# All projections, the turned shift and stage 6's product in two row tiles of TensorE

## The edit

Each projection is made in two steps. In the first the lower 64 rows of the contraction go to one PSUM bank and the upper 64 rows to the other; in the second they change banks and add to what is there, after a semaphore that says that the first step is done. Other work stands between the steps. The turned shift goes in two row tiles, each half of its columns to a bank of its own. Stage 6's product goes in two row tiles, as those of stages 0 to 5, and is finished by two additions a half. The matmuls that only keep the array busy go in pairs of row tiles too, and there are 6 calls' worth of them in the order instead of 16. The orders of all engines are new; GpSimd's has 36 attn_lo, 33 attn_hi and 5 v_hi where it had 38, 30 and 7, VectorE's 12 attn_lo where it had 10, ScalarE's 15 attn_hi and 3 v_hi where it had 18 and 1.

```diff
@@ -26,12 +26,17 @@
+LOWER, UPPER = slice(0, 64), slice(64, 128)
...
-WHOLE = (6, 7)
+WHOLE = (7,)
...
@@ the orders of all engines are written anew; of TensorE's, the part around stage 3's projections @@
-V.2.0.0 ET.1.7.1 ET.1.6.2 PH.1.2 E.3.4.0 ET.1.4.1 PH.1.3 E.3.1.2 PH.1.1 E.3.3.1 PV.1.2 E.3.7.0 PV.1.0 E.3.2.2 PV.1.3
...
+PV.1.2 E.3.6.1 ET.1.6.0 PV.1.3 QX.4.0.2 E.3.7.0 QK.4.0.2 ET.2.1.1 PV.1.0 VX.2.0.0 ET.2.0.1 ET.2.2.2 V.2.0.0 E.3.1.1
...
@@ and VectorE's end @@
-max.7.4 finish.5.1 v32.7.0 rows.7.1 lo.6.3 lo.6.4 finish.6.0 finish.6.1 lo.7.1 lo.7.3 lo.7.6 lo.7.4 finish.7.0
-finish.7.1
+max.7.1 max.7.3 lo.6.1 finish.6.0 rows.7.1 v32.7.0 lo.6.4 v_lo.7.0 finish.6.1 lo.7.2 lo.7.6 lo.7.5 lo.7.1 lo.7.4
+finish.7.0 finish.7.1
@@ -293,6 +300,11 @@
 
             return added_rows[h] if added(s, h) else shift_rows[s % 2][0:2 * len(tiles_of(s, h))]
 
+        def shift_in_banks(s, h):
+
+            rows = P if added(s, h) else 2 * len(tiles_of(s, h))
+            return ring_tile("shift", s, h)[0:rows].rearrange("r (b q) -> r b q", b=2)[:, :, 0:64]
+
         @block.sync
         def _(sp):
             sp.dma_start(weights[:], weights_in).then_inc(weights_loaded, 16)
@@ -552,13 +564,12 @@
                                         op=ALU.max, negate=True).then_inc(max_made, 1)
 
             def shift_to_rows(s, h):
-                rows = P if added(s, h) else 2 * len(tiles_of(s, h))
                 dve.wait_ge(shift_mm, nth_shift[s, h])
                 if not added(s, h):
                     for r, g in [use[1:3] for use in DVE_USES if use[0] == "rows" and not added(*use[1:3])]:
                         if r in (s, s - 2) and nth_rows[r, g] < nth_rows[s, h]:
                             dve.wait_ge(shift_placed[r][g], 32)
-                nc.vector.tensor_copy(rows_of(s, h)[:], ring_tile("shift", s, h)[0:rows, 0:P]
+                nc.vector.tensor_copy(rows_of(s, h)[:].rearrange("r (b q) -> r b q", b=2), shift_in_banks(s, h)
                                       ).then_inc(shift_in_rows, 1)
 
             def finish(s, h):
@@ -613,28 +624,39 @@
                         nc.tensor.matmul(ring_tile("raw", 0, n)[:, part], weights[:, n * P:(n + 1) * P],
                                          x_all[:, 0, part], start=True, stop=True).then_inc(made, 1)
 
-            def project_qk(s):
-                to = ring_tile("QK", s, 0)
+            def change_banks(step):
+                return ((LOWER, step), (UPPER, 1 - step))
+
+            def project_qk(s, step):
+                to = ring_tile("QX", s, 0)
                 weight = weights[:, LAYER0 * P:(LAYER0 + 1) * P] if layer(s) == 0 else late[:, LAYER1]
-                x_ready(s)
-                if s == B:
-                    pe.wait_ge(late_loaded, 16)
-                wait_for_ring(pe, "QK", s, 0)
-                for h in range(2):
+                if step == 0:
+                    x_ready(s)
+                    if s == B:
+                        pe.wait_ge(late_loaded, 16)
+                    wait_for_ring(pe, "QX", s, 0)
+                else:
+                    pe.wait_ge(qk_first_mm, nth_qk[s, 0])
+                for rows, h in change_banks(step):
                     part = slice(h * HALF, (h + 1) * HALF)
-                    last = nc.tensor.matmul(to[:, part], weight, x_all[:, s, part], start=True, stop=True)
-                last.then_inc(qk_mm, 1)
-
-            def project_v(s):
-                to = ring_tile("V", s, 0)
-                if s == 0:
-                    pe.wait_ge(late_loaded, 16)
-                x_ready(s)
-                wait_for_ring(pe, "V", s, 0)
-                for j in range(TILES):
-                    last = nc.tensor.matmul(to[:, j * C:(j + 1) * C], x_all[:, s, j * P:(j + 1) * P],
-                                            late[:, WV + layer(s), :], start=True, stop=True)
-                last.then_inc(v_mm, 1)
+                    last = nc.tensor.matmul(to[:, part], weight[rows], x_all[rows, s, part], start=step == 0, stop=step == 1)
+                last.then_inc(qk_mm if step else qk_first_mm, 1)
+
+            def project_v(s, step):
+                to = ring_tile("VX", s, 0)
+                if step == 0:
+                    if s == 0:
+                        pe.wait_ge(late_loaded, 16)
+                    x_ready(s)
+                    wait_for_ring(pe, "VX", s, 0)
+                else:
+                    pe.wait_ge(v_first_mm, nth_v[s, 0])
+                for j in range(SLOTS):
+                    for rows, h in change_banks(step):
+                        chunk = slice((SLOTS * h + j) * P, (SLOTS * h + j + 1) * P)
+                        last = nc.tensor.matmul(to[:, chunk], x_all[rows, s, chunk], late[rows, WV + layer(s)],
+                                                start=step == 0 and j == 0, stop=step == 1 and j == SLOTS - 1)
+                last.then_inc(v_mm if step else v_first_mm, 1)
 
             def energies(s, i):
                 to, rows = ring_tile("E", s, i), slice(i * P, (i + 1) * P)
@@ -657,8 +679,10 @@
                 pe.wait_ge(shift_cut, nth_parts[s, h])
                 parts = added_parts[h][:].rearrange("p a c -> p (a c)") if added(s, h) else (
                     parts_of(s, h))
-                to = ring_tile("shift", s, h)[0:P if added(s, h) else 2 * len(tiles_of(s, h)), 0:P]
-                nc.tensor.matmul(to, parts, units[:, IDENTITY], start=True, stop=True).then_inc(shift_mm, 1)
+                to = shift_in_banks(s, h)
+                for n, rows in enumerate((LOWER, UPPER)):
+                    last = nc.tensor.matmul(to[:, n], parts[rows], units[rows, IDENTITY, rows], start=True, stop=True)
+                last.then_inc(shift_mm, 1)
 
             def energies_transposed(s, k):
                 q_over_k, k_over_q = qk_of(s)
@@ -729,7 +753,8 @@
 
             def keep_warm(count):
                 for _n in range(count):
-                    nc.tensor.matmul(out_psum[:, HALF:N], zeros[:, 0:P], zeros[:], start=True, stop=True)
+                    nc.tensor.matmul(out_psum[:, 0:HALF], zeros[0:64, 0:P], zeros[0:64], start=True, stop=True)
+                    nc.tensor.matmul(out_psum[:, HALF:N], zeros[64:128, 0:P], zeros[64:128], start=True, stop=True)
 
             pe.wait_ge(zeros_made, 1)
             keep_warm(WARM_UP)
@@ -742,10 +767,10 @@
                     times_v_high(s, i)
                 elif what == "PV":
                     times_v(s, i)
-                elif what == "V":
-                    project_v(s)
-                elif what == "QK":
-                    project_qk(s)
+                elif what in ("VX", "V"):
+                    project_v(s, what == "V")
+                elif what in ("QX", "QK"):
+                    project_qk(s, what == "QK")
                 elif what == "raw":
                     if i == 0:
                         project_raw()
```

More of the change, by code:

```diff
@@ L46 @@
 PE_ORDER = """
[L47 to L51, removed]
@@ L52 @@
-V.2.0.0 ET.1.7.1 ET.1.6.2 PH.1.2 E.3.4.0 ET.1.4.1 PH.1.3 E.3.1.2 PH.1.1 E.3.3.1 PV.1.2 E.3.7.0 PV.1.0 E.3.2.2 PV.1.3
[L53 to L66, removed]
+raw.0.0.0 raw.0.1.1 E.0.4.2 QX.1.0.0 E.0.6.1 QK.1.0.0 E.0.0.2 warm.0.2 E.0.3.0 E.0.2.1 E.0.1.2 warm.0.2 E.0.7.0
@@ new lines @@
+E.0.5.1 VX.0.0.2 V.0.0.2 E.1.5.0 QX.2.0.1 warm.0.1 shift.0.0.2 QK.2.0.1 ET.0.1.2 ET.0.3.0 warm.0.1 ET.0.2.2
+shift.0.1.1 ET.0.0.0 E.1.1.1 VX.1.0.2 E.1.2.0 V.1.0.2 PH.0.2 ET.0.6.1 E.1.7.2 ET.0.5.0 E.1.6.1 E.1.0.0 E.1.4.2
+E.1.3.1 PH.0.3 E.2.6.0 PH.0.1 E.2.5.2 PV.0.1 E.2.1.1 PV.0.0 shift.1.1.0 E.2.3.2 ET.0.4.0 PV.0.3 E.2.0.1 PV.0.2
+QX.3.0.0 ET.0.7.2 QK.3.0.0 ET.1.2.1 PH.0.6 ET.1.1.2 PV.0.6 ET.1.3.1 PV.0.7 ET.1.0.2 E.2.7.0 ET.1.7.1 PH.0.5 E.2.2.2
+PH.0.4 E.2.4.1 PV.0.5 PV.0.4 ET.1.4.0 ET.1.5.2 E.3.4.0 PH.1.1 E.3.3.1 PH.1.2 E.3.0.2 PH.1.3 PV.1.1 shift.2.1.0
@@ new lines @@
+PV.1.2 E.3.6.1 ET.1.6.0 PV.1.3 QX.4.0.2 E.3.7.0 QK.4.0.2 ET.2.1.1 PV.1.0 VX.2.0.0 ET.2.0.1 ET.2.2.2 V.2.0.0 E.3.1.1
+PH.1.5 ET.2.4.2 PH.1.4 E.3.5.0 PV.1.5 ET.2.3.2 PH.1.6 E.3.2.1 PV.1.4 PV.1.6 E.4.5.2 PV.1.7 VX.3.0.0 E.4.0.1 ET.2.6.2
+V.3.0.0 PH.2.2 shift.3.1.2 PH.2.1 E.4.2.0 E.4.3.1 ET.2.7.2 PV.2.0 ET.2.5.2 PV.2.2 PH.2.3 E.4.4.1 PV.2.1 ET.3.2.0
+PV.2.3 QX.5.0.2 ET.3.1.0 QK.5.0.2 ET.3.0.1 PH.2.6 ET.3.3.0 PH.2.4 E.4.1.1 PV.2.6 ET.3.6.0 PV.2.4 E.4.7.2 PH.2.5
+E.4.6.0 PV.2.7 PV.2.5 VX.4.0.1 ET.3.5.2 E.5.6.0 V.4.0.1 PH.3.1 ET.3.7.2 PH.3.2 E.5.2.1 ET.3.4.0 PV.3.1 PH.3.3
@@ new lines @@
+shift.4.1.2 E.5.1.0 PV.3.3 PV.3.2 E.5.4.2 E.5.0.1 PV.3.0 QX.6.0.0 ET.4.1.2 QK.6.0.0 ET.4.2.1 PH.3.6 ET.4.3.2 PH.3.5
+ET.4.5.1 PV.3.5 E.5.5.2 PH.3.4 E.5.7.0 PV.3.6 PV.3.4 E.5.3.1 PV.3.7 VX.5.0.2 ET.4.4.0 ET.4.0.1 V.5.0.2 PH.4.3
+ET.4.6.0 E.6.0.1 PV.4.0 shift.5.1.0 PH.4.1 E.6.1.2 ET.4.7.1 PV.4.3 E.6.5.0 PH.4.2 E.6.3.1 PV.4.2 PV.4.1 QX.7.0.2
+ET.5.1.0 QK.7.0.2 ET.5.3.1 PH.4.6 ET.5.2.0 PH.4.4 PV.4.6 E.6.7.1 ET.5.6.0 E.6.4.2 PV.4.7 E.6.6.0 PH.4.5 E.6.2.1
+PV.4.4 PV.4.5 VX.6.0.2 ET.5.5.0 V.6.0.2 ET.5.4.1 PH.5.1 ET.5.0.0 PH.5.3 E.7.6.2 shift.6.1.1 PV.5.3 E.7.0.0 PH.5.2
@@ new lines @@
```

(49 more changed lines are left out.)

## The computation

```python
for each layer, image b:                      # x: 4 x 128 x 1024
    q = Wq @ x + bq;  k = Wk @ x + bk         # 16 x 1024
    v = Wv @ x + bv                           # 128 x 1024
    attn = softmax(q.T @ k, axis=-1)          # 1024 x 1024
    x = gamma * (v @ attn.T) + x
```

## The kernel as it stood

| what | before |
|---|---|
| median of 3 runs | 198.1 us (197.54 to 198.36) |
| profiled execution, its time and its span | 197.3 us, 195.5 us |
| VectorE, ScalarE, GpSimd busy | 144.8, 157.2, 160.6 us |
| granted TensorE clock | 1.0 of full |
| attn_lo on GpSimd (38) and VectorE (10), mean of one | 2489 ns, 2019 ns |
| attn_hi on GpSimd (30), v_hi in the chain | 1094 ns, about 0.8 us |

### One profiled run, no edit

The page is one execution under the profiler, slowest core; times in us unless marked ns, Lnnn a source line. Parts: engine busy times, 40 slices in busy tenths (PEclk is TensorE's granted clock), DMA queues, the critical chain, the costliest instruction groups (busy, mean ns, idle before and its releaser), DMA issues.

```text
span 195.5 us, 3150 instructions
## 1 busy us (share of the span) xinstructions
PE 183.0 (94%) x1117; PEld 120.8 (62%) x1119; DVE 144.8 (74%) x134; ACT 157.2 (80%) x224; POOL 160.6 (82%) x122
## 2 busy tenths in 40 slices
PE   7899999989999999998989999999999999979973
PEld 2336357554688557585854786855875876645650
DVE  0358887998798894898776996889778983555932
ACT  2256899998999979999998789988979997968400
POOL 2358144999989999999999699999998969986970
PEclk9999999999999999999999999999999999999999
DMA  6910802200130004013000130001410101002002
GB/s 177 344 70 0 215 3 43 66 0 7 29 80 0 5 5 107 0 33 81 0 3 0 27 84 5 3 0 56 109 57 3 54 0 57 3 8 99 0 0 107
DMA packets 3869, 9.48 MB, mean 49 GB/s; under 512 B 544, under 2 KB 912, under 8 KB 3856
## 3 DMA queue, kind: packets, MB, share of 16 engines
q1 hardware_dynamic: 3856, 9.30, 16.2%
HBM read 2.89 MB, written 2.10 MB: 25 GB/s over the span
## 4 chain that ended last, share of the span: by engine, by line
POOL 41%; PE 31%; DVE 12%; issue 9%; ACT 6%; POOLq 0%; DVEq 0%; ACTq 0%
POOL attn_lo L352 26%; PE out_psum L698 8%; POOL attn_hi L347 7%; DVE attn_lo L546 6%; PE ring L649 5%; POOL v_lo L364 5%; DVE neg_max L551 4%; PE out_psum L696 4%; ACT ring L460 4%; PE ring L625 3%; PE out_psum L732 3%; PE ring L673 3%; PE ring L635 2%; PE ring L613 2%; ACT attn L472 1%
## 5 line engine op out<-in xcount | busy, mean ns | idle before, releaser
L352 POOL TENSOR_TENSOR attn_lo<-attn,attn_hi 128x1024 fp32r<-128x1024 f32 x38 | 94.1, 2489 | 6.4 <-ACT attn_hi L478 5.8
L551 DVE TENSOR_REDUCE neg_max<-ring 128x1 f32<-128x1024 f32 x64 | 76.1, 1221 | 15.1 <-PE ring L651 14.4
L460 ACT ACTIVATE ring<-ring,neg_max 128x1024 f32<-128x1024 f32 x64 | 69.6, 1088 | 11.7 <-DVE neg_max L551 11.2
L472 ACT ACTIVATE attn<-ring 128x1024 f32<-128x1024 f32 x64 | 63.2, 1025 | 8.2 <-PE ring L675 5.6
L347 POOL TENSOR_SCALAR attn_hi<-attn 128x1024 fp32r<-128x1024 f32 x30 | 32.5, 1094 | 5.9 <-ACT attn L472 5.3
L673 PE MATMUL ring<-qk,qk_swapped 64*128 64x512 f32 x64 | 26.6, 453 | 1.2 <-ACT attn L472 0.4
L649 PE MATMUL ring<-qk_swapped,qk 64*128 64x512 f32 x56 | 25.5, 456 | 1.7 <-ACT attn L472 0.7
L675 PE MATMUL ring<-qk_swapped,qk 64*128 64x512 f32 x64 | 27.0, 459 | 0.0
L651 PE MATMUL ring<-qk,qk_swapped 64*128 64x512 f32 x56 | 25.8, 461 | 0.0
L698 PE MATMUL out_psum<-attn_hi,v_hi 64*128 64x512 f32 x72 | 22.6, 393 | 0.3 <-POOL attn_hi L347 0.3
L699 PE MATMUL out_psum<-attn_hi,v_hi 64*128 64x512 f32 x72 | 22.6, 393 | 0.0
(11 more groups left out here) (73 smaller groups left out, 359.5 us busy)
## 6 DMA issues: line engine op xcount, KB each, us to landing
qk_swapped<-qk SPq DMA_DIRECT2D x16, 256.0 KB, 3.7
out_dram<-x_all SPq DMA_DIRECT2D x8, 256.0 KB, 2.0
x_all<-x_in SPq DMA_DIRECT2D x3, 512.0 KB, 7.1
x_all<-x_in SPq DMA_DIRECT2D x2, 256.0 KB, 3.0
late<-late_in SPq DMA_DIRECT2D x1, 320.0 KB, 6.0
units<-units_in SPq DMA_DIRECT2D x1, 320.0 KB, 6.3
weights<-weights_in SPq DMA_DIRECT2D x1, 131.0 KB, 2.2
qk<-shift_rows SPq DMA_DIRECT2D x7, 8.0 KB
```

The costliest lines, as they stand in the source:

```text
L352: nc.gpsimd.tensor_tensor(attn_lo[:, k - 1], attn[:, k], attn_hi[:, k - 1].bitcast(fp32), ALU.subtract).then_inc(cut_made["lo", "gpsimd"], 1)
L460: nc.scalar.activation(e[:], e[:], ACT.Exp, bias=neg_max[s][:, i:i + 1], accum_out=row_sum[s][:, i:i + 1]).then_inc(sum_made, 1)
L472: nc.scalar.activation(attn[:, k], ring_tile("ET", s, k)[:].rearrange("p (a n) -> p a n", a=2), ACT.Exp).then_inc(attn_made, 1)
L551: nc.vector.tensor_reduce(neg_max[s][:, i:i + 1], ring_tile("E", s, i)[:], axis=AX.X, op=ALU.max, negate=True).then_inc(max_made, 1)
```

## Timing with the edit

Run time stayed within half a per cent, down by 0.43%.

| what | before | after |
|---|---|---|
| median | 198.13 us (14 runs) | 197.22 us (14 runs), ratio 0.9957 (0.994 to 0.9975) |
| span of the profiled execution | 195.5 us | 195.2 us |
| TensorE, GpSimd busy | 183.0, 160.6 us | 179.7, 155.7 us |
| VectorE, ScalarE busy | 144.8, 157.2 us | 152.5, 156.6 us |
| granted clock, mean over the span | 1.0 | 0.991 |

What follows compares the result with a forecast made beforehand. TensorE together with GpSimd was taken to bound the kernel. Removing 28 excursions of 0.3 us frees 8 us of TensorE's time, about half is lost, so 198.1 - 4 = 194.1 us, range 190.5 to 197.6.

Steps and rivals of the forecast that it cites:

- One excursion: TensorE's row-tiled stream: entering and leaving whole-array matmuls costs about 0.3 us; 28 removed free 8 us of TensorE's time.
- GpSimd has about 3 us less: GpSimd's new order: two attn_lo and two v_hi fewer, three attn_hi more, about 3 us less work there.
- About half of TensorE's 8 us: Share of TensorE's freed time lying where GpSimd or ScalarE ends the waits, so lost; about 4 us reach the end.
- Added are a second step for each projection: Projections: a second step each, with other work between the steps; named as an addition, given no time.
- The other side: Kernel's end: stage 6's shared accumulator makes halves wait, adding 6 us, so 200 us; slower by over 0.5% had chance 0.13.

## Review

### Why the prediction was wrong

**The main cause.** About 8 us of TensorE's time were freed (by the starts of its instructions), as predicted, but little of it reached the end: neither TensorE's nor GpSimd's time alone is what the end waits for. In the kernel before, leaving out 6.4 us of matmuls took it from 198.02 to 197.73 us (ratio 0.9982, 0.996 to 1.0004); leaving out 7.1 us of GpSimd's work gave a ratio of 0.9998 (0.9978 to 1.0018); both together gave 1.1 us. In the kernel after, the same 6.4 us of matmuls were worth 0.4 us, within the noise, and 6.3 us of GpSimd's work about 1.5 us. So what holds the end is neither of these two engines alone. ScalarE and VectorE were not tried in this way; that it is the waits among all engines is argued from these runs and not shown.

**"One excursion" of whole-array matmuls out of the row-tiled stream "costs about 0.3 us", 28 of them 8 us.** Right in size, as far as one place of each kind tells. By the starts of the instructions V went from 2.24 to 1.79 us, QK from 2.22 to 2.01 us, a turned shift from 0.40 to 0.11 us, 7.7 us in all without stage 6. It is spread differently: each V gave 0.45 us, so more than the excursion, and each QK 0.21 us, less.

**GpSimd has about 3 us less.** Its busy time fell by 4.9 us, VectorE's rose by 7.7 us. Right in kind, but its worth is not shown: leaving out 7.1 us of GpSimd's work in the kernel before brought nothing, 6.3 us in the kernel after about 1.5 us.

**"About half of TensorE's 8 us lies where GpSimd or ScalarE ends the waits and is lost. So about 4 us should reach the end."** This is the step that failed. Half was taken from TensorE's busy share (183.0 of 195.5 us) and from the shares of the chain, and no run had priced it. With 6.4 us of matmuls left out of the kernel before, 0.3 us came through in the median, and about 1 us in the two executions whose clock stayed at full (197.02 and 197.05 us). The chain names one path, and others are almost as long: when 7.1 us of GpSimd's work were left out, TensorE's share of the chain went from 31 to 47% and the chain kept its length. A likely reason, argued and not shown, is that each instruction waits for one of three ring buffers or for another engine's piece, in an order fixed beforehand, so that a shorter instruction on one engine mostly waits longer.

**Not in the forecast: the clock.** With TensorE freed, and with 6 instead of 16 calls of the matmuls that keep the array busy, it was busy for 2.09 of 4 us at 36 to 40 us and then worked at 1.2 GHz for 3 us. In a variant with zero-adding matmuls in those gaps, the two executions whose clock stayed at full took 196.2 and 196.3 us and six with a mean of 0.991 had a median of 197.4 us, so about 1.1 us of gain was given back. The Trainium skill, "TensorE: Matmul & The Clock Gate", What's actually happening, names the two rates of 1.2 and 2.4 GHz; the trace agrees, with pairs at 0.43 us during the fall and 0.23 us outside it.

**"Added are a second step for each projection, with other work between the steps".** The forecast named this and put no time on it, and that is its second miss. With the old orders and the projections tiled, one piece of work between the steps, the kernel took 204.3 us; with the steps back to back 201.3 us. The work between them frees TensorE's time (1.79 us for a V with work between its steps in the kernel after, 2.31 us with the steps back to back), but it delays the projection's result and holds its ring buffer, 3 us here. With the new orders and everything on the whole array the kernel took 207.7 us. So against 198.1 us the tiling alone costs 6 us and the new orders alone cost 10, and only both together gain 0.9 us. How much of the tiling's latency is still paid in the new orders was not measured apart.

**The other side: stage 6's two halves share one accumulator and the end of the kernel gets 6 us longer.** It did not come. Stage 6 was finished at 178.45 + 0.75 = 179.2 us, before at 179.0 us, and from stage 5's end to stage 7's the kernel after needs 30.7 us, before 32.0 us, though VectorE has five attn_lo left there where it had four.

### What to carry to other kernels

Where four engines are each busy for 75 to 95% in hand-written orders, price an engine's time before you forecast with it: leave out a few microseconds of its work and look at the end; neither the busy share nor the share of the chain told it here. In this kernel 8.1 us more of TensorE's time cost 10 us, while leaving out 6 to 7 us on one engine brought nothing to a quarter of it, as if the orders were cut to the durations that they were written with. Before you read a difference of 1 us from two traces, see how far their starts lie apart. And when work is taken from TensorE, look for the stretch in which its clock then falls.

### What the runs showed of the hardware

- A gap of 0.10 us on going from pairs of 64-row tiles to the whole array, and 0.11 us behind it before the second pair; a step of V in row tiles (16 records, 0.81 us) starts at the usual cadence, but the second pair behind it starts 0.31 instead of 0.23 us after the first.
- TensorE's clock fell to half after a stretch with 2.09 of 4 us busy, in pieces with gaps of 0.29 to 0.69 us, without ever standing still for long. Filling those gaps kept it up there, and in the profiled execution of that variant the fall came 20 us later instead, again behind pairs with gaps of 0.41 to 0.69 us.
- The warm-up at the start ended 0.6 us later in some traces (5.76 against 5.12 us) whichever form its matmuls had: the same ten on the whole array took 3.81 us in the kernel before and 4.45 us in the run that left out some of GpSimd's later work.
